# A new start for a two-layer CIN kernel: native layer 0 for six blocks, layer 0 of two blocks moved into block 1, zeros between

**Profiler page.** How to read it: one execution, slowest core, us unless ns; L and a number is a source line. 1 busy time by engine, 2 the same in 40 slices (tenths; PEclk the granted TensorE clock), 3 DMA queues, 4 the chain that set the end, 5 groups by cost and what they waited for, 6 DMA issues and landing times.

```text
span 992.8 us, 14653 instructions
## 1 busy us (share of the span) xinstructions
PE 956.9 (96%) x3648; PEld 687.2 (69%) x3648; DVE 915.5 (92%) x594; ACT 831.8 (84%) x1811; POOL 908.7 (92%) x287
## 2 busy tenths in 40 slices
PE   4599999999999999999999999999999999999998
PEld 1366777767777677776777677776777777777775
DVE  2679999989999899999999899998999999999997
ACT  2488888989988899888998898898898988988874
POOL 1499999999999899998999899998999999999932
PEclk8799999999999999999999999999999999999999
DMA  9889888879889798988979888897978979887750
GB/s 259 246 233 291 242 237 261 256 199 284 233 235 264 214 253 252 253 227 241 256 219 275 233 230 257 236 247 237 257 223 254 259 219 262 256 230 222 211 132 11
DMA packets 129777, 233.47 MB, mean 235 GB/s; under 512 B 15352, under 2 KB 16760, under 8 KB 129592
## 3 DMA queue, kind: packets, MB, share of 16 engines
q1 hardware_dynamic: 128344, 231.86, 83.4%
q10 hardware_dynamic: 1376, 1.05, 0.4%
HBM read 161.09 MB, written 0.39 MB: 163 GB/s over the span
## 4 chain that ended last, share of the span: by engine, by line
PE 83%; ACT 3%; POOL 3%; DMA 3%; issue 3%; SPq 2%; DVE 2%; ACTq 0%; POOLq 0%; DVEq 0%
PE y L559 21%; PE y L573 19%; PE y L542 11%; PE y L580 10%; PE y L566 10%; PE y L545 5%; PE y L586 5%; DMA rot<-x_rows 2%; PE y L516 1%; POOL rot L287 1%; ACT unused L368 1%; POOL al L296 1%; ACT bh L383 1%; DMA eo<-rl 1%; DVE zb L482 1%
## 5 line engine op out<-in xcount | busy, mean ns | idle before, releaser
L296 POOL TENSOR_TENSOR al<-za,ah 128x1024 fp32r<-128x1024 f32 x128 | 306.9, 2397 | 41.0 <-ACT ah L389 41.0
L487 DVE TENSOR_TENSOR bl<-zb,bh 128x1024 fp32r<-128x1024 f32 x256 | 300.4, 1215 | 30.8 <-ACT bh L383 30.5
L482 DVE TENSOR_TENSOR zb<-xb,hid 128x2048 f32<-128x2048 f32 x128 | 294.3, 2300 | 20.9 <-DMA hid<-y0r 7.8
L287 POOL TENSOR_TENSOR rot<-x,rot 128x2048 f32<-128x2048 f32 x62 | 286.9, 4627 | 10.8 <-DMA rot<-x_rows 10.8
L482 DVE TENSOR_TENSOR za<-xb,hid 128x2048 f32<-128x2048 f32 x128 | 291.9, 2280 | 0.0
L292 POOL TENSOR_TENSOR sql<-rot,sqh 128x2048 fp32r<-128x2048 f32 x61 | 283.9, 4654 | 0.2
L383 ACT ACTIVATE bh<-zb 128x1024 fp32r<-128x1024 f32 x256 | 246.3, 1013 | 24.4 <-PE y L566 12.6
L573 PE MATMUL y<-za,w1n 128*128 128x512 f32 x512 | 240.6, 592 | 0.0
L559 PE MATMUL y<-bh,w1h 128*128 128x512 f32 x512 | 202.2, 395 | 13.6 <-ACT bh L383 13.4
L559 PE MATMUL y<-bh,w1l 128*128 128x512 f32 x512 | 201.6, 394 | 0.0
L354 ACT ACTIVATE sqh<-rot 128x1024 fp32r<-128x1024 f32 x122 | 122.5, 1053 | 49.0 <-POOL rot L287 48.5
(11 more groups left out here) (39 smaller groups left out, 892.2 us busy)
## 6 DMA issues: line engine op xcount, KB each, us to landing
rot<-x_rows SPq DMA_DIRECT2D x256, 256.0 KB, 4.1
xbs<-x_rows SPq DMA_DIRECT2D x256, 256.0 KB, 5.0
hid<-y0r SPq DMA_DIRECT2D x256, 256.0 KB, 4.2
x<-x_rows SPq DMA_DIRECT2D x64, 256.0 KB, 4.3
eo<-rl SPq DMA_DIRECT2D x32, 128.0 KB, 5.7
xa<-x_rows SPq DMA_DIRECT2D x30, 128.0 KB, 4.7
xm<-x_rows SPq DMA_DIRECT2D x30, 128.0 KB, 4.7
za<-w_tiles SPq DMA_DIRECT2D x1, 1024.0 KB, 11.5
```

Of the source, the lines that this page charges most:

```text
L287: nc.gpsimd.tensor_tensor(rot[:, m % 2], x4[:, m % 2, :].unsqueeze(1).broadcast_to([P, 4, C]), rot[:, m % 2], ALU.mult).then_inc(s_sq, 1)
L296: nc.gpsimd.tensor_tensor(al[:, v // 2], za[:, v // 2, 2:4], ah[:, v // 2], ALU.subtract).then_inc(s_al, 1)
L482: nc.vector.tensor_tensor(to, fields, hid8[:, b % 2], ALU.mult).then_inc(s_m, 1)
L487: nc.vector.tensor_tensor(bl[:, v // 2, k], zb[:, k], bh[:, v // 2, k], ALU.subtract).then_inc(s_bl, 1)
```

**Starting point.**

- time, median of 3 (range): 995.85 us (994.54 to 996.06)
- profiled execution: its time, its span: 994.56 us, 992.8 us
- TensorE busy: 956.9 us (96%)
- VectorE busy: 915.5 us (92%)
- GpSimd busy: 908.7 us (92%)
- ScalarE busy: 831.8 us (84%)
- DMA, mean over the span: 235 GB/s

**Reference program.**

```
x: (512, 32, 64) float32;  w0: (128, 1024), w1: (128, 2048), float32
hidden = x
for layer i in (0, 1):
    z = einsum('bhd,bfd->bhfd', hidden, x).reshape(B, -1, D)
    y = relu(einsum('bcd,oc->bod', z, w_i) + b_i)
    layer 0: hidden = y[:, :64], direct = y[:, 64:]
    layer 1: direct = y
out = concat(direct of both layers).sum(-1)        # (512, 192)
```

**Modification.** The rest of the first four blocks becomes a native matmul per block with 32 rows of float32 weights (`rs`) and products (`xa`), both loaded or formed in place; `wr` is filled by a loaded array with zeros in it and no longer by small DMAs. NATIVE0 goes from 3 to 6, so the squares of blocks 3 to 5 are not split. Layer 0 of blocks 0 and 1 stays ahead of block 0; that of blocks 2 and 3, which was within blocks 0 and 1, is now placed at two points within block 1. After the layer 0 of blocks 0 and 1 TensorE runs 4 and 3 matmuls of zeros, and 9 instead of 6 at the very start. The order of the first transfers and of the first operations of every engine is new, and five instead of three blocks are written out ahead of the loop.

```diff
-NATIVE0 = 3
+NATIVE0 = 6
 SQUARES_DVE = 2
-WARM_UP = 6
-FIRST, BODY, TRIPS = 3, 8, 6
-def cin_kernel(nc: bass.Bass, x_rows, w0_near, w0_far, w1_tiles, b0, b1, out):
+WARM_UP = 9, 4, 3
+FIRST, BODY, TRIPS = 5, 8, 6
...
         def y0_of(n):
-            return y[:, (n - 1) % 2, :]
+            return y[:, 1 if n == 1 else 0 if n == 2 else (n - 1) % 2, :]
...
+            load_fields(0, 0, (0,))
             sp.dma_start(bias0[:, :], b0).then_inc(s_b_in, 16)
             sp.dma_start(bias1[:, :], b1).then_inc(s_b_in, 16)
-            load_fields(0, 0)
-            sp.dma_start(za[:, 0].rearrange("p k c -> p (k c)"), w1_tiles).then_inc(s_w1_in, 16)
             load(1, 0)
...
-            put_wr()
-            copy_rest(0, 0)
+            copy_y0(0, 0)
+            load_fields(0, 0, (1,))
+            load_fields(1, 0)
+            copy_y0(1, 0)
+            load(2, 0)
+            load_first_rest(sp, 1)
+            load(3, 0)
             load_rest(1, 0)
-            load_fields(1, 0)
...
-                if b % GROUP == 0 and 2 <= b // GROUP + 2 < GROUPS:
+                if b % GROUP == 0 and 2 <= b // GROUP + 1 < GROUPS:
...
-                if 0 <= n <= LAST:
+                if 2 <= n <= LAST:
                     copy_y0(n, past)
-                if n == 0:
-                    load(2, 0)
-                if 3 <= m + 2 <= LAST:
+                if b == 0:
+                    load(4, 0)
+                if b == 1:
+                    copy_rest(1, 0)
+                    load_rest(2, 0)
+                if 5 <= m + 2 <= LAST:
                     load(m + 2, past)
...
+            def first_rest(i):
+                rows = slice(2 * F * i, 2 * F * (i + 1))
+                pool.wait_ge(s_first_xa_in[i], 32)
+                if i == 1:
+                    pool.wait_ge(s_sq, 1)
+                nc.gpsimd.tensor_tensor(xa[rows, 0, :], xa[rows, 0, :], xm[rows, 0, :], ALU.mult).then_inc(s_rest, 2)
+                pool.wait_ge(s_rest, 2 * (i + 1))
...
-            rest(0, 0)
-            rest_low(0, 0)
+            first_rest(0)
+            low_a(0, 1, 0)
+            low_a(0, 3, 0)
+            square(2, 0)
+            first_rest(1)
+            low_a(1, 1, 0)
+            square(3, 0)
+            low_a(1, 3, 0)
+            rest(1, 0)
+            square(4, 0)
+            rest_low(1, 0)
...
-            for to, row in ((xa, 0), (xm, 16)):
-                rows = bass.AP(x_rows.tensor, x_rows.offset + row * N, [[N, F], [C, 2], [1, N - C]])
-                for i in range(2):
-                    act.dma_start(to[2 * F * i:2 * F * (i + 1), :], rows[:, :, 2 * i * C:(2 * i + 1) * C]
-                                  ).then_inc(s_xa_in, 16)
+            act.dma_start(w0a, w0_near.rearrange("(j p) o -> p j o", p=P)).then_inc(s_w0_in, 16)
+            act.dma_start(w0b, w0_far.rearrange("(j p) o -> p j o", p=P)).then_inc(s_w0_in, 16)
+            act.dma_start(za[:, 1, 2, :], w_rest).then_inc(s_wr_in, 16)
+            load_first_rest(act, 0)
+            act.dma_start(za[:, 0].rearrange("p k c -> p (k c)"), w1_tiles).then_inc(s_w1_in, 16)
...
+            nc.scalar.activation(wr[:, :, :], rs[:, :, :], ACT.Copy).then_inc(s_wr_high, 1)
+            fields(0, 0, 0)
+            relu0(0, 0)
...
+                if b == 0:
+                    relu0(1, 0)
+                    for i in range(SB):
+                        sum0(1, i, 0)
...
+                if b == 1:
+                    relu0(2, 0)
...
-            dve.wait_ge(s_wr_in, 32)
-            nc.vector.tensor_tensor(rs[:, :], ra, rb, ALU.add).then_inc(s_wr_sum, 1)
+            dve.wait_ge(s_wr_in, 16)
+            nc.vector.tensor_tensor(rs[:, :, :], rest_raw[:, 0], rest_raw[:, 1], ALU.add).then_inc(s_wr_sum, 1)
             dve.wait_ge(s_wr_high, 1)
-            nc.vector.tensor_tensor(wr_low[:, :], rs[:, :], wr_high[:, :], ALU.subtract).then_inc(s_wr_low, 1)
-            for n in range(1, SQUARES_DVE):
-                first_squares(n, 0)
-                first_squares(n, 2)
...
+            for n in range(1, SQUARES_DVE):
+                first_squares(n, 0)
+                first_squares(n, 2)
...
         @block.tensor
         def _(pe):
             def rest_terms(n, past):
-                if n < 2:
-                    pe.wait_ge(s_wr_put[n], 64)
+                if n < GROUP:
+                    row = 2 * F * (n // 2)
+                    pe.wait_ge(s_wr_sum, 1)
+                    pe.wait_ge(s_rest, 2 * (n // 2 + 1))
+                    nc.tensor.matmul(y0_of(n), rs[row:row + F, n % 2, :], xa[row:row + F, 0, :],
+                                     start=False, stop=True).then_inc(s_y0, 1)
+                    return
+                if n == GROUP:
+                    pe.wait_ge(s_wr_low, 2)
                 pe.wait_ge(s_eo_in[n % 8 // 2], eo_landed(n, past))
                 nc.tensor.matmul(y0_of(n), wr[:, n % 2, :], eo[:, n // GROUP % 2, n % GROUP // 2, :],
                                  start=False, stop=True).then_inc(s_y0, 1)
...
                     pe.wait_ge(s_w0_sum, 1)
-                if n == 2:
-                    pe.wait_ge(s_relu0, 1)
+                if n in (1, 3):
+                    pe.wait_ge(s_relu0, n)
+                if n == 2 or n >= 4:
+                    pe.wait_ge(s_relu1, 1 if n == 2 else n - 2)
                 for j in range(4):
                     if n < SQUARES_DVE:
...
+            def keep_warm(stage):
+                for _ in range(WARM_UP[stage]):
+                    nc.tensor.matmul(y1_of(0), y1r[:, 0:P], y1r[:, :], start=True, stop=True)
             def iteration(b, past):
                 n = b + AHEAD
-                if b >= 0:
-                    high_terms(b, 0, past)
-                    whole(b, 1, past)
-                    high_a(b, 1, past)
-                    low_terms(b, 0, past)
-                if 0 <= n <= LAST:
+                if b in (-2, -1):
+                    layer0(n, 0)
+                    keep_warm(n + 1)
+                if b < 0:
+                    return
+                high_terms(b, 0, past)
+                whole(b, 1, past)
+                if b == 1:
+                    layer0(2, 0)
+                high_a(b, 1, past)
+                low_terms(b, 0, past)
+                if 4 <= n <= LAST:
                     layer0(n, past)
-                if b >= 0:
-                    low_a(b, 1, past)
-                if b >= 0:
-                    high_terms(b, 2, past)
-                if b >= 0:
-                    whole(b, 3, past)
-                    high_a(b, 3, past)
-                    low_terms(b, 2, past)
-                    low_a(b, 3, past)
+                low_a(b, 1, past)
+                high_terms(b, 2, past)
+                whole(b, 3, past)
+                if b == 1:
+                    layer0(3, 0)
+                high_a(b, 3, past)
+                low_terms(b, 2, past)
+                low_a(b, 3, past)
             pe.wait_ge(s_warm_zero, 1)
-            for _ in range(WARM_UP):
-                nc.tensor.matmul(y0_of(0), y1r[:, 0:P], y1r[:, :], start=True, stop=True)
+            keep_warm(0)
             blocks(pe, iteration)
```

More of the change, by code:

```diff
@@ L52, in cin_kernel @@
         NS = len(SPLIT_TILES)
[L53 removed]
+        w0s, rs = sb("w0s", [P, 4, P]), sb("rs", [P, 2, P])
         w0h, w0l = sb("w0h", [P, 4, P], F32R), sb("w0l", [P, 4, P], F32R)
@@ L101, in cin_kernel @@
         s_hid_in = [sem("s_hid_in0"), sem("s_hid_in1")]
-        s_xbs_in = [sem("s_xbs_in0"), sem("s_xbs_in1")]
-        s_xa_in = sem("s_xa_in")
+        s_first_xbs_in, s_xbs_in = sem("s_first_xbs_in"), [sem("s_xbs_in0"), sem("s_xbs_in1")]
+        s_first_xa_in, s_xa_in = [sem("s_first_xa_in0"), sem("s_first_xa_in1")], sem("s_xa_in")
         s_eo_in = [sem(f"s_eo_in{i}") for i in range(4)]
@@ L135, in rot_landed, with xbs_landed, rl_done @@
             return landed(4, n, past) - 32 * (n % 2 == 0)
+        def xbs_landed(n, past):
+            return landed(UNITS, n, past) - 32 * (n % 2 == 0)
         def eo_landed(n, past):
-            return 16 * (n // 8 + 1) + 2 * past
+            return 16 * ((n - GROUP) // 8 + 1) + 2 * past
+        def rl_done(g, past):
+            return GROUP * g + past
         def fields_done(b, pair, past):
@@ L164, in cin_kernel, with load_first_rest @@
         block = ctx.enter_context(nc.Block())
+        def load_first_rest(eng, i):
+            for to, row in ((xa, 0), (xm, 16)):
+                rows = bass.AP(x_rows.tensor, x_rows.offset + row * N, [[N, F], [C, 2], [1, N - C]])
+                eng.dma_start(to[2 * F * i:2 * F * (i + 1), 0, :], rows[:, :, 2 * i * C:(2 * i + 1) * C]
+                              ).then_inc(s_first_xa_in[i], 16)
         @block.sync
@@ L188, in load, with load_fields @@
                     load_rot(n, j, past, s_first_rot_in if n == 0 and j < 2 else s_rot_in[n % 2])
-            def load_fields(n, past):
+            def load_fields(n, past, pairs=(0, 1)):
                 if n >= 2:
```

(117 more changed lines are left out.)

67 lines of the change are left out of this document (24 added, 43 removed).

**Forecast.** The prediction took TensorE to bound the kernel past the start, so only starting that regime sooner gains. Terms 10 + 2.6 - 2.5 - 2, then about 2 us for POOL and ACT, gave 10 us: 985.8 us, range 980 to 992.

**Outcome.** New time over old: 1.0132, so slower.

The changed kernel takes 1008.02 us (median of 4 runs, 1005.86 to 1015.45) against 995.95 us before (994.54 to 997.40): a ratio of 1.0132, 95% interval 1.0091 to 1.0173. It is 12.1 us slower. One execution each of two later runs fell in a slow state and is left out of their figures. The profiled execution took 1009.05 us, with a span of 1007.2 us.

What follows compares the result with a forecast made beforehand.

Steps and rivals of the forecast that it cites:

- The first steps: Start of block 0: y0 at about 18 us, first product 9.2 us later, near 27, 10 us earlier.
- The zeros: Matmuls of zeros at the start: hold the clock, granted at 0.74 from 40 to 50 us; up to 2.6 us gained.
- The further matmuls: TensorE: three further native blocks and four native rests cost 2 to 3 us more.
- the late copies of block 2 and the zeros: Layer 0 of block 2, inside block 1, may make its copies late; with zeros ahead of layer 1, 2 us lost.
- strongest way to a slower kernel: Blocks 2 and 3: late copies stall VectorE about 6 us in each, ending near 998 us; slower had chance 0.05.
- whatever is saved ahead of that regime: Past the start, TensorE-bound (busy 178.77 of 180 us, 120 to 300 us): time saved before it should arrive at the end.
- GpSimd's and ScalarE's lighter load: POOL and ACT, freed of three splits: about 2 us gained.

**Why the prediction was wrong.**

The prediction was 985.8 us; the kernel took 1008.0 instead of 995.95, 12.1 us slower.

**The main cause.** The change puts layer 0 of blocks 2 and 3 within block 1 instead of within blocks 0 and 1, and the hidden rows of block 2 then reach VectorE late: VectorE waits 9.35 us for them. With layer 0 put back (and the loads and GpSimd's order fitted to it) the kernel took 1000.1 us, 8.0 less. The second cause is the edge of the loop (where one trip ends and the next begins; passing it is a return), which the change moved by two blocks: with the edge moved in the old kernel alone, that one took 998.6 against 995.7, some 3 us more (ratio 1.0035, 1.0016 to 1.0054). Together that is about 11 of the 12.1 us. With the start repaired and the edge put back, which also takes one return of the loop (worth about 3.6 us) out of the program, the kernel took 993.6 us.

In the traces a block is counted from VectorE's sum of the block ahead to its own. At the end of block 0 the changed kernel is 14.0 us ahead of the old one: 8.9 us from the earlier first product, and 5.1 of layer 0 that is only put off. By block 8 it is 10.2 us behind, and the loop costs 4 more. With layer 0 put back the profiled execution is still 5.8 us behind at block 8, so its place does not explain all that is lost in the start.

**The first steps were right, in part by luck.** The native rest was to free y0 of block 0 near 18 us, and the first product to come 9.2 us later, near 27 instead of 37.53. It came at 28.64, but y0 was done at 21.1 and the way from there took 7.6 us: two misses that nearly cancel. The zeros were to hold the clock, and layer 1 began at the upper level: 1.00 from 40 to 50 us instead of 0.74. They do not do so alone: with layer 0 of block 2 back within block 0 TensorE stood idle 3.94 us ahead of it, and the same stretch had 0.83. No run leaves the zeros out. The further matmuls were put at 2 to 3 us. TensorE was busy 22 us more, but this work was no measurable cost: with start and edge repaired the same 3660 matmuls were busy 969.1 us, 12.2 more than before, and the kernel took 993.6 us.

**The term that was mis-sized.** The prediction took 2 us for the late copies of block 2 and the zeros. VectorE waited 9.35 us for these copies, and block 1 took 28.3 us instead of 15.4. The order is: layer 0 of block 2 cannot start before TensorE's place for it in block 1; there TensorE waited 3.2 us for the squares, and the matmuls ran at a granted clock of 0.68; then come ReLU, the copies' issue at 60.58, and landing at 67.03, while VectorE had been free since 57.7 (67.03 less 9.35). Loading the rows of block 2 earlier removed TensorE's wait and left VectorE's at 7.1 us (1006.8 us in all): the place in the order made up the larger part, the load the smaller. The prediction's strongest way to a slower kernel (it gave slower a chance of 0.05) was this very wait, put at some 6 us in each of blocks 2 and 3 and 998 us in all. It was 9.35 and 1.54 us, and other losses came on top.

**The step that failed.** The prediction held TensorE for the only engine that bounds the kernel past the start, and said that whatever is saved ahead of that regime should arrive at the end. The 8.9 us saved did not arrive. GpSimd is nearly as full as TensorE: in the old kernel, from 300 to 700 us, it is busy 389.8 of 400 us, TensorE 395.3. From 41 to 150 us it was idle 25.4 us in the changed kernel, 18.9 us of it while its squares waited for rows, and 2.2 us before. The prediction counted 2 us gained from GpSimd's and ScalarE's lighter load; but a native block holds its rows until TensorE's layer 0 instead of GpSimd's split, so the load two blocks on comes later, and blocks 2 to 6 took 16.2 to 17.4 us instead of 14.3 to 15.2. Splitting block 5 again shortened blocks 4 to 6 by 5.7 us and lengthened block 2 by 2.6. Putting the hidden copies ahead of these loads gained nothing (1012.0 us): squares later still kept ScalarE, and through it VectorE, waiting 8 us in each of two blocks.

How much of the loss is GpSimd's is not shown. With layer 0 put back, supplying GpSimd better on top changed the time from 1000.1 to 999.4 us, which is within the spread. One profiled execution of that start reached block 8 1.2 us ahead of the old kernel; one of the same start with the edge put back reached it 6.3 us behind.

**The part that was not seen.** FIRST, the number of blocks written out ahead of the loop, went from 3 to 5, and the prediction gave it no term. From block 9 to 61 the old kernel takes 769.1 us, the old kernel with FIRST = 5 takes 773.2, and so does the changed kernel. With the edge put back in the changed kernel it took 999.7 us, but that has one return of the loop fewer, worth about 3.6 of the 8.3 us gained.

The returns are not what grew: the five blocks with one take 90.3 us together in the changed kernel and 90.7 in the old one. The added time lies in five other blocks, 10, 18, 26, 34 and 42, which take 15.3 to 15.5 us. They carry a copy by ScalarE of 1.04 us, one block in four, behind which VectorE waits 1.14 us in block 18; in the old kernel these blocks also hold the return, and the copy stands in time that ScalarE loses there anyway. That the copy is the cause is read from these rows and was not tested. Nor was it found what makes a return take its time: ScalarE stands idle 3.5 to 4.4 us at one in the changed kernel, and 2.5 to 2.6 us, behind that copy, in the old one. The Trainium skill, "Advanced Engine Details and Errata", section ISA Cache, says that an engine's instruction cache (32KB, 128KB on TensorE) has only two lines of 256 instructions; no run here shows whether loading code makes that idle time.

**What to carry to other kernels.**

A head start of one engine is kept only if everything that feeds the next blocks moves with it: before counting a shorter prologue in full, follow the second and third block through loads, squares, copies and products, and find which engine beside the busiest has little slack to catch up (here GpSimd, busy 389.8 of 400 us in the steady stretch). Moving work to a later place in an engine's order delays all that hangs on it (here the copies of block 2), and a lead that comes from work put off is not a gain. When a prologue grows, the place of the loop's edge is part of the change: time it alone, and look at which blocks change length. One profiled execution is not enough to judge a start: here two executions of one start, with the edge at two places, were 7.5 us apart at block 8.

**What the runs showed of the hardware.**

A return of the loop is not free: the block with it takes 17.7 to 18.6 us, in the kernel before as in the changed one, against 14.3 for most others. Its own cost did not depend on where it lay here (90.7 and 90.3 us for the five blocks); what it can hide beside it did, and with the return two blocks away from ScalarE's copy of 1.04 us, blocks 9 to 61 took 4.1 us more.

After 2.03 us of idle time at a return TensorE's granted clock was 0.53 for the next 3.42 us, eight matmuls 0.43 us apart instead of 0.23; that is its lower level, 1.2 of 2.4 GHz. After 1.23 us of idle time at a return of the old kernel it stayed at 1.00, and so it did after 2.16 us at another return of the changed kernel (block 36): the length of the idle time does not tell these apart. The Trainium skill, "TensorE: Matmul & The Clock Gate", Part 1, says that the gate knows these two rates only; the rows agree in that stretch, with 0.53 as its mean.

Behind the changed start DMAs took longer to land, at nearly the same rate. From 120 to 150 us in the changed kernel the DMA share was 1.07 at 249 GB/s, and the copies of hidden rows took a median of 10.4 us to land, against 4.2 over the whole run; in the kernel before the same stretch had 0.85 at 245 GB/s and 3.9 us. That loads and copies come in a bunch there and queue is the likely reading; no run tested it. The row of the changed kernel's stretch:

```profile
hid<-y0r SPq DMA_DIRECT2D x8, 256.0 KB, 10.4
```
